# A decoder layer on eight cores: delta-weight products moved to the front, and the first query chunk projected in two-part arithmetic

## What was changed

`whole_query` goes away: query jobs 0 and 1 become `query(0)` and `query(1)`, in two-part arithmetic like the others, so ScalarE rounds the first chunk and VectorE and GpSimd each make half of its low part. `fold_delta` moves to stand directly behind the turning of the rows, and its chunk `wvT` is loaded second in place of sixth. ScalarE makes the high part of the rows before `x_whole`, which waits for the low part too. The lists of jobs of all engines are ordered anew from there to the start of the experts: among others `gather_rows` goes to the start of VectorE's list, `pick_rows` from the query stage to behind the last `row_max`, `key_gain` ahead of the Wo chunks, and the four `spread_rows` of GpSimd go later. "..." stands for the rest of the lists, which permute the same jobs.

```diff
-CHUNKS = ([("wq", g) for g in range(4)] + [("wk", 0), ("wvT", 0), ("wv", 0)] + [("wo", g) for g in range(4)]
+CHUNKS = ([("wq", 0), ("wvT", 0)] + [("wq", g) for g in range(1, 4)] + [("wk", 0), ("wv", 0)] + [("wo", g) for g in range(4)]
           + [("cwk", 0), ("ctx", 0), ("cwk", 1), ("cwq", 0), ("cwq", 1), ("fold", 0), ("fold", 1), ("cwq", 2), ("cwq", 3)]
           + [("fold", j) for j in range(2, 8)])
 ATTN = ([("wq", g) for g in range(4)] + [("wvT", 0), ("wk", 0), ("wv", 0)] + [("wo", g) for g in range(4)] + [("cwq", g) for g in range(4)]
@@ -46,7 +46,7 @@
 CHUNK = {c: i for i, c in enumerate(CHUNKS)}
 CHUNK_COLS = {"fold": 768, "ctx": 512}
 STAGES, LASTING = 8, 4
-SPLITS = [c for c in CHUNKS if c[0] not in ("wvT", "fold") and c != ("wq", 0)]
+SPLITS = [c for c in CHUNKS if c[0] not in ("wvT", "fold")]
 SPLIT = {c: i for i, c in enumerate(SPLITS)}
 
 SLOT_OF_CHUNK = {("wq", 0): 0, ("wq", 1): 1, ("wq", 2): 2, ("wq", 3): 3, ("wk", 0): 4, ("wvT", 0): 5, ("wv", 0): 6, ("wo", 0): 7, ("wo", 1): 0,
@@ -57,7 +57,7 @@
 STAGED_BEFORE = [STAGE_OF[:c].count(STAGE_OF[c]) for c in range(len(CHUNKS))]
 
 
-LOWS_DVE = [(("wq", 1), 0), (("wq", 2), 0), (("wq", 3), 0), (("wk", 0), 0), (("wk", 0), 1), (("wv", 0), 0), (("wo", 0), 0), (("wo", 0), 1), (("wo", 1), 0),
+LOWS_DVE = [(("wq", 0), 0), (("wq", 1), 0), (("wq", 2), 0), (("wq", 3), 0), (("wk", 0), 0), (("wk", 0), 1), (("wv", 0), 0), (("wo", 0), 0), (("wo", 0), 1), (("wo", 1), 0),
             (("wo", 1), 1), (("wo", 2), 0), (("wo", 2), 1), (("wo", 3), 0), (("cwk", 0), 0), (("ctx", 0), 0), (("ctx", 0), 1)]
 LOWS_POOL = [(c, i) for c in SPLITS for i in range(2) if (c, i) not in LOWS_DVE]
 LAST_LOW_DVE = {c: max([LOWS_DVE.index(x) + 1 for x in LOWS_DVE if x[0] == c], default=0) for c in SPLITS}
@@ -78,8 +78,8 @@
 
 START_JOBS = ([("rows1", 0)] + [("q", i) for i in range(8)] + [("k", 0), ("k", 1), ("v", 0), ("v", 1)])
 JOBS = START_JOBS + [
-    ("fold", 0), ("fold", 1), ("fold", 2), ("fold", 3), ITEMS[0], ("fold", 4), ("fold", 5), ("fold", 6), ITEMS[1], ITEMS[2], ("fold", 7), ("rows2", 0),
-    ITEMS[3], ITEMS[4], ITEMS[5], ITEMS[6], ITEMS[7], ("rows2", 1), ITEMS[8], ITEMS[9], ITEMS[10], ITEMS[11], ITEMS[12], ITEMS[13], ITEMS[14],
+    ("fold", 0), ("fold", 1), ("fold", 2), ITEMS[0], ("fold", 3), ("fold", 4), ("fold", 5), ("fold", 6), ITEMS[1], ITEMS[2], ("fold", 7), ("rows2", 0),
+    ITEMS[3], ITEMS[4], ITEMS[5], ITEMS[6], ITEMS[7], ITEMS[8], ("rows2", 1), ITEMS[9], ITEMS[10], ITEMS[11], ITEMS[12], ITEMS[13], ITEMS[14],
     ITEMS[15], ("rows3", 0), ("rows3", 1)]
 JOB = {j: i for i, j in enumerate(JOBS)}
 TWO_PARTS = {j: i for i, j in enumerate([j for j in JOBS if j[0] in ("rows1", "rows2", "rows3", "v", "fold")])}
@@ -359,8 +359,6 @@
                     name, g = chunk
                     if name == "wvT":
                         sp.wait_ge(sem["vd_folded"], 1)
-                    elif chunk == ("wq", 0):
-                        sp.wait_ge(sem["job_done"], JOB[("q", 1)] + 1)
                     elif name == "fold":
                         sp.wait_ge(sem["job_done"], JOB[("fold", g)] + 1)
                     else:
@@ -463,13 +461,13 @@
                 nc.gpsimd.memset(s["neghalf"][:], -0.5).then_inc(sem["consts_set"], 1)
                 nc.gpsimd.memset(s["wgd_wide"][:], 0.0).then_inc(sem["wide_zero"], 1)
                 pool.wait_ge(sem["consts_set"], 1)
-                first_norms(), low("wq", 1), low("wq", 2), widen_gates(), low("wq", 3), low("wv", 0), low("wo", 3), low("cwk", 0), normalise(0)
-                low("cwk", 1), item_norm(0), normalise(1), low("cwq", 0), normalise(2), item_norm(1), normalise(3), normalise(4), item_norm(2)
...
-                item_norm(11), normalise(10), item_norm(12), normalise(11), spread_rows(0), item_norm(13), item_norm(14), normalise(12)
-                gate_up_low(0), spread_rows(1), item_norm(15), normalise(13), normalise(14), norm(4), spread_rows(2), normalise(15), normalise(16)
-                spread_rows(3), router_low(), norm(5), gate_up_low(1)
+                first_norms(), widen_gates(), low("wq", 0), low("wq", 1), low("wq", 2), low("wq", 3), low("wv", 0), low("wo", 3), low("cwk", 0)
+                normalise(0), item_norm(0), normalise(1), low("cwk", 1), normalise(2), low("cwq", 0), normalise(3), normalise(4), item_norm(1)
...
+                item_norm(15), router_low(), normalise(13), normalise(14), spread_rows(0), norm(4), normalise(15), normalise(16), spread_rows(1)
+                norm(5), spread_rows(2), gate_up_low(1), spread_rows(3)
 
                 for d in range(2, DUOS):
                     gate_up_low(d)
@@ -493,7 +491,7 @@
 
                 def whole_rows():
 
-                    act.wait_ge(sem["job_done"], JOB[("rows1", 0)] + 1)
+                    job_taken(act, ("rows1", 0))
                     nc.scalar.activation(s["x_whole"][:].rearrange("p k n -> p (k n)"), job_source(("rows1", 0)), ACT.Copy).then_inc(sem["x_whole_ready"], 1)
 
                 def turned(r):
@@ -592,20 +590,20 @@
                 nc.scalar.preload_act_table(ACT.Exp)
 
 
-                whole_rows(), job("rows1", 0), high(("wq", 1)), job("q", 0), high(("wq", 2)), job("q", 1), job("q", 2), high(("wq", 3)), job("q", 3)
-                job("q", 4), high(("wk", 0)), job("q", 5), high(("wv", 0)), high(("wo", 0)), job("q", 6), job("q", 7), high(("wo", 1))
-                high(("wo", 2)), high(("wo", 3)), gate_exp(), job("k", 0), high(("cwk", 0)), high(("ctx", 0)), job("k", 1), high(("cwk", 1))
...
+                high(("wq", 0)), job("rows1", 0), whole_rows(), high(("wq", 1)), job("q", 0), high(("wq", 2)), job("q", 1), high(("wq", 3))
+                job("q", 2), job("q", 3), high(("wk", 0)), job("q", 4), high(("wv", 0)), job("q", 5), high(("wo", 0)), job("q", 6), high(("wo", 1))
+                job("q", 7), high(("wo", 2)), high(("wo", 3)), job("k", 0), high(("cwk", 0)), high(("ctx", 0)), gate_exp(), job("k", 1), job("v", 0)
...
 
                 for i in range(LAG, DUOS + 1):
                     silu(i)
@@ -829,21 +827,21 @@
                     dve.wait_ge(sem["chain"], 7)
                     nc.vector.tensor_tensor(s["madd"][:], s["bias0"][:], s["keep_neg"][:], ALU.add).then_inc(sem["chain"], 1)
 
-                stats(0), stats(1), moments(0), moments(1), rows(0), rows(1), job("rows1", 0), low("wq", 1), low("wq", 2), low("wq", 3), pick_rows()
-                low("wk", 0), low("wv", 0), take_delta(), low("wo", 0), gather_rows(), low("wo", 1), take_parts(), low("wo", 2), clamp_gates()
-                key_biases(), low("wo", 3), low("cwk", 0), low("ctx", 0), mask(0), row_max(0), job("v", 0), job("v", 1), mask(1), invert(0)
-                row_max(1), job("fold", 0), row_max(2), invert(1), sums(0), job("fold", 1), p_lo(0), row_max(3), key_gain(), job("fold", 2), scale(0)
...
+                stats(0), moments(0), gather_rows(), stats(1), moments(1), rows(0), rows(1), job("rows1", 0), low("wq", 0), low("wq", 1), low("wq", 2)
+                low("wq", 3), low("wk", 0), low("wv", 0), take_delta(), key_gain(), low("wo", 0), low("wo", 1), take_parts(), low("wo", 2)
+                clamp_gates(), low("wo", 3), key_biases(), low("cwk", 0), low("ctx", 0), mask(0), row_max(0), job("v", 0), row_max(1), job("v", 1)
...
+                pick_rows(), stats(4), p_lo(14), moments(4), invert(15), rows(4), o_lo(13), p_lo(15), job("rows3", 0), p_lo(16), o_lo(14)
...
 
                 for i in range(LAG, DUOS + 1):
                     product(i)
@@ -899,23 +897,13 @@
                 def query(i):
                     def wanted():
                         job_taken(pe, ("rows1", 0))
+                        if i == 1:
+                            pe.wait_ge(sem["x_whole_ready"], 1)
                         if i % 2 == 0:
                             pe.wait_ge(sem["w_lo_dve"], LOWS_DVE.index((("wq", i // 2), 0)) + 1)
                         else:
                             pe.wait_ge(sem["w_lo_pool"], LOWS_POOL.index((("wq", i // 2), 1)) + 1)
                     project_heads("q", i, s["wq"], wanted)
-
-                def whole_query(i):
-
-                    chunk_loaded(pe, ("wq", 0))
-                    pe.wait_ge(sem["x_whole_ready"], 1)
-                    bank_free(("q", i))
-                    w = stage(("wq", 0)).rearrange("p (k n) -> p k n", k=KT)
-                    for j in range(2):
-                        for kt in range(KT):
-                            mm = nc.tensor.matmul(job_bank(("q", i))[:, j * TOK:(j + 1) * TOK], w[:, kt, (2 * i + j) * HD:(2 * i + j + 1) * HD], s["x_whole"][:, kt, :],
-                                                  start=(kt == 0), stop=(kt == KT - 1), skip_group_check=True)
-                    mm.then_inc(sem["job_done"], 1)
 
                 def key(i):
                     project_heads("k", i, [w[:, 0:1] for w in s["wkv"]], lambda: split_low_ready(pe, ("wk", 0)))
@@ -1174,19 +1163,19 @@
```

(76 more changed lines are left out.)

4 lines of the change are left out of this document (removed).

## The program it belongs to

```python
def attention(h, Wq, Wk, Wv, Wg, Wd, Wo):          # 16 query heads, 4 key heads, head width 128
    q_flat, k_flat, v_flat = h @ Wq, h @ Wk, h @ Wv
    gate  = q_flat @ Wg
    delta = v_flat @ Wd
    bias = (sigmoid(gate) * delta).transpose(0, 2, 1)
    allowed = causal & (bias > 0)
    logits = where(allowed, q @ k.T * HD ** -0.5 + bias, lowest)
    return softmax(logits) @ v @ Wo
x = x + attention(layernorm(x), ...)
x = x + cross_attention(layernorm(x), ctx_1024, ...)
h = x
return x + sum_over_top8(weight_e * (silu(h @ gate_e) * (h @ up_e)) @ down_e) + sigmoid(h @ w) * shared(h)
```

## Where the time went without the edit

| | |
|---|---|
| time, median of 3 runs | 215.11 us (214.8 to 215.3) |
| the profiled execution's own time | 215.29 us |
| its span, slowest core | 213.1 us (cores 211.3 to 213.1) |
| PE busy | 198.4 us, 93% |
| PEld (weight loads) busy | 183.6 us, 86% |
| DVE busy | 149.4 us, 70% |
| ACT busy | 134.5 us, 63% |
| POOL busy | 108.9 us, 51% |
| DMA moved | 26.20 MB, mean 123 GB/s |
| chain that ended last | PE 75%, DVE 16%, ACT 3%, DMA 2% |

### Its profile

One profiled execution on the slowest core, in us unless ns is written; L12 is line 12 of the kernel. 1 busy time (PEld: TensorE's weight loads), 2 busy tenths in 40 slices (PEclk: granted clock), 3 DMA queues, 4 the chain that ended last, 5 costly groups with the idle time before them and its releaser, 6 DMA issues.

```text
span 213.1 us, 4104 instructions; the slowest of 8 cores (211.3 to 213.1 us)
## 1 busy us (share of the span) xinstructions
PE 198.4 (93%) x1469; PEld 183.6 (86%) x1469; DVE 149.4 (70%) x293; ACT 134.5 (63%) x312; POOL 108.9 (51%) x99
## 2 busy tenths in 40 slices
PE   0499998999999899999999998999999999999994
PEld 0389977888898688888899998999999999999993
DVE  0423679999998784888878877757777675566643
ACT  2336659897888757589998753575546546655420
POOL 1155323387167187464867444648545645577400
PEclk9999999999999999999999999999999999999999
DMA  5999785854220000650004399716845641000001
GB/s 139 309 318 280 238 205 193 230 196 148 77 74 0 0 3 0 117 193 3 3 0 136 78 277 284 249 27 185 247 155 148 166 132 51 0 3 0 5 0 49
DMA packets 7492, 26.20 MB, mean 123 GB/s; under 512 B 1072, under 2 KB 1968, under 8 KB 7472
## 3 DMA queue, kind: packets, MB, share of 16 engines
q1 hardware_dynamic: 7184, 25.83, 41.0%
q10 hardware_dynamic: 288, 0.11, 0.2%
HBM read 25.67 MB, written 0.26 MB: 122 GB/s over the span
## 4 chain that ended last, share of the span: by engine, by line
PE 75%; DVE 16%; ACT 3%; DMA 2%; issue 1%; POOL 1%; DVEq 0%; ACTq 0%; POOLq 0%
PE bank L111 19%; PE bank L113 19%; PE bank L112 19%; PE bank L997 4%; PE bank L916 3%; PE bank L1081 3%; PE bank L1011 3%; DMA s_X<-x 2%; DVE s_woL L650 2%; PE bank L1141 2%; ACT s_probs L515 2%; DVE s_nmax L679 1%; PE bank L970 1%; DVE s_sums L709 1%; DVE s_stats L632 1%
## 5 line engine op out<-in xcount | busy, mean ns | idle before, releaser
L424 POOL TENSOR_TENSOR s_probs<-s_probs,s_rinv 128x512 f32<-128x512 f32 (+1 forms) x17 | 16.8, 991 | 23.4 <-DVE s_rinv L683 23.4
L765 DVE TENSOR_TENSOR s_act<-bank,s_silu 128x512 f32<-128x512 f32 x16 | 11.0, 688 | 15.5 <-PE bank L113 15.5
L430 POOL TENSOR_TENSOR s_item_rstd<-s_item_var,s_neghalf 128x4 f32<-128x4 f32 x16 | 16.1, 1010 | 11.0 <-DVE s_item_var L711 10.6
L111 PE MATMUL bank<-s_wdnH,s_innerL 128*128 128x256 f32 x64 | 18.2, 284 | 0.0
L112 PE MATMUL bank<-s_wdnL,s_innerH 128*128 128x256 f32 x64 | 18.1, 283 | 0.0
L113 PE MATMUL bank<-s_wdnH,s_innerH 128*128 128x256 f32 x64 | 18.1, 283 | 0.0
L585 ACT ACTIVATE s_innerH<-bank 128x512 fp32r<-128x512 f32 x16 | 9.5, 595 | 13.6 <-DVE bank L775 13.6
L578 ACT ACTIVATE s_silu<-bank 128x512 f32<-128x512 f32 x16 | 9.5, 596 | 12.7 <-PE bank L113 12.6
L758 DVE TENSOR_TENSOR s_wdnL<-s_raw,s_wdnH 128x512 fp32r<-128x512 f32 x16 | 15.4, 965 | 2.4 <-ACT s_wdnH L561 2.4
L440 POOL TENSOR_TENSOR s_wgu3L<-s_raw,s_wgu3H 128x512 fp32r<-128x512 f32 x8 | 11.2, 1422 | 8.7 <-ACT s_wgu3H L554 8.7
L440 POOL TENSOR_TENSOR s_wgu0L<-s_raw,s_wgu0H 128x512 fp32r<-128x512 f32 x8 | 11.1, 1411 | 7.5 <-ACT s_wgu0H L554 7.5
(11 more groups left out here) (239 smaller groups left out, 779.6 us busy)
## 6 DMA issues: line engine op xcount, KB each, us to landing
s_raw<-experts SPq DMA_DIRECT2D x16, 768.0 KB, 5.7
s_stage<-attn SPq DMA_DIRECT2D x17, 512.0 KB, 7.9
s_stage<-fold SPq DMA_DIRECT2D x8, 384.0 KB, 3.6
s_X<-x SPq DMA_DIRECT2D x1, 256.0 KB, 4.1
s_stage<-ctx SPq DMA_DIRECT2D x1, 256.0 KB, 2.9
s_raw<-shared SPq DMA_DIRECT2D x1, 256.0 KB, 2.9
out<-s_X SPq DMA_DIRECT2D x2, 128.0 KB, 2.1
s_router<-router SPq DMA_DIRECT2D x1, 66.0 KB, 1.9
```

The lines of the kernel that those rows point to most:

```text
L111: nc.tensor.matmul(out, ll, rh, start=start, stop=False, skip_group_check=True)
L424: nc.gpsimd.tensor_tensor(probs, probs, unit_slot("rinv", u)[:, heads_of(i)].unsqueeze(2).to_broadcast(list(probs.shape)), ALU.mult).then_ ...
L430: nc.gpsimd.tensor_tensor(item_slot("item_rstd", r), item_slot("item_var", r), s["neghalf"][:], ALU.pow).then_inc(sem["item_rstd_ready"], 1)
L765: nc.vector.tensor_tensor(s["act"][:, d % ACT_RING, :], up_ps[d % 2][:], s["silu"][:, d % PAIRED, :], ALU.mult).then_inc(sem["act_ready"], 1)
```

## Expected

TensorE was taken to bound the changed stretch: 3.5 us from the split plus 1.7 from moving fold_delta, less 1.3 for later queries and 0.2 for gather_rows, made 3.7 us earlier; forecast 211.4 us, range 209.9 to 213.6.

## Timing with the edit

The kernel now needs 1.4% more time.

The changed kernel took 218.2 us (median of four executions, 217.59 to 218.88; 218.64 is the median with the fifth, of 236.8 us) against 215.3 us before (median of 5), ratio 1.0136 with a 95% interval of 1.0094 to 1.0179: about 2.9 us slower. The profiled execution has spans of 213.7 to 216.7 us (before: 211.3 to 213.1). A span runs from the first to the last instruction of a core; the time is about 2.2 us more than that of the slowest core.

What follows compares the result with a forecast made beforehand.

Steps and rivals of the forecast that it cites:

- The sum at the start: From turned rows to last query: split, moved delta products, later query start and gather_rows together bring 3.7 us earlier.
- The 0.2 us that it set aside: Start of the kernel: gather_rows ahead of the first norm may cost another 0.2 us.
- The value of the split: Query jobs 0 and 1: 24 products at 0.12 us, 2.9 us, replace 6.38 us unrounded, 3.5 us less.
- The cost of a later start: First query product: queries start at about 10.8 us in place of 9.5, costing 1.3 us.
- the gap: TensorE's idle time behind the turned rows, 8.8 to about 10.6 us: fold_delta fits there, taking 1.7 us out from later.
- the supply: Query chunks: parts keep up, high part 1.06 us and GpSimd's half low part 1.79, against 2.9 of products per chunk.
- The lists: New order of the engines' job lists: nothing on average, with 1 us either way.
- the danger: Later pick_rows and spread_rows delay second norm and experts by over 1 us, VectorE's stretch swallowing the gain: 215.8 us; slower 0.06.
- VectorE's full stretch: Behind the queries VectorE is busy 12.29 of 12.70 us; the whole of it was expected to move up.
- the middle: After VectorE's stretch TensorE is busy for 38.56 of 40 us, so what arrives earlier stays earlier.

Runs made afterwards that it cites:

- the one exchange in VectorE's list undone: Changed kernel with choose_end(1) ahead of product(0) again in VectorE's list: 216.78 us, ratio 1.0072 to the kernel before.
- the new lists alone: Changed kernel with the old start (jobs 0 and 1 unrounded, delta products between jobs 6 and 7, old load order): 216.51 us, ratio 1.0073.
- idle products ahead of the old start: Kernel before, plus 6 products of the identity with itself before the rows are turned and 1 behind: 214.71 us, one execution.
- the split alone: Changed kernel with fold_delta back between query jobs 6 and 7 and loads in the old order, first chunk still split: 217.33 us, ratio 1.0109.
- the move alone: Changed kernel with query jobs 0 and 1 unrounded again, behind the moved delta products, wvT loaded second: 218.52 us, ratio 1.0176.
- idle products ahead of the changed start: Changed kernel plus 6 products of the identity with itself before the rows are turned and 4 behind: 217.94 us, one execution.

## Review

### Why the prediction was wrong

**There are two causes of about equal size. The change moves and splits work at the start, where TensorE runs at its lower clock and the work takes up to twice the time that the prediction gave it (the moved delta products 3.6 us, not 1.7; the 24 split products 4.2 to 5.3 us, not 2.9), and a reordered list of VectorE makes TensorE wait 1.6 us at the start of the experts.** The changed kernel is 1.36% slower (2.9 us). With its new lists but the old start it is 0.73% slower (1.6 us), and with the one exchange in VectorE's list undone 0.72%. So about 1.3 us are the start and about 1.4 are that exchange, each to within about 1 us by the intervals. The profiled executions agree: against the new lists with the old start the gates start 2.1 us later (27.3 against 25.2, medians of the cores), and against the kernel before the new lists win 0.7 us in the middle and lose 1.8 behind the first silu.

*The sum at the start.* The prediction had the queries start 1.3 us later, at 10.8, and the stretch behind that start 5.2 us shorter (3.5 for the split, 1.7 for the delta products). Measured, as medians of the cores, they start 4.5 us later, at 13.35, and the stretch is 2.7 us shorter. The 0.2 us that it set aside for `gather_rows` ahead of the first norm may be the 0.4 us by which the first query product comes later with the new lists alone (9.2 against 8.8).

*The value of the split was mis-sized.* The prediction took 6.38 us of unrounded products off and put 24 split products at a spacing of 0.12 us in their place, 3.5 us less. But 6.38 us was measured mostly at 1.2 GHz, at the very start of TensorE's work, and 0.12 us at 2.4 GHz, later. In the changed kernel the first products come 0.21 us apart, up to 15.9 to 20.7 us depending on the core, and the first 24 of them take 4.2 to 5.3 us. With idle products ahead of the old start, five cores ran the unrounded products in 3.7 us, against 2.9 for 24 split ones at 0.12 us: like for like the gain is roughly 1.3 us low (6.4 against 24 times 0.213) or 0.8 high, not 3.5. The sign to see was in the chain of waits before: sixteen records of 256 columns in 6.38 us, 0.40 us each, and the next products at 0.12 us.

*The cost of a later start was right in kind, but is not paid back.* The queries can't start before the chunk's high and low parts and the rows' low part are there. With the split alone, on the new lists, they started at 10.3 to 11.5 us in place of 9.1 to 9.8, 2.0 us later in the median, and that eats more than the 1.3 us: the gates start 1.7 us later and the time goes from 1.0073 to 1.0109 of before.

*The delta products don't fit in the gap.* They were to run from 8.8 to 10.6, in 1.7 us, in idle time. They start when their chunk, the turned value weights, lands, at 9.5 to 11.1 us, after a wait of 0.4 to 2.6 us for it, and take 3.6 us at the lower clock, twice what they took between the last query jobs. So the queries start at 13.0 to 14.6 and not at 10.8. The stretch at the lower clock of the products behind them is no shorter for it: with the move alone the unrounded products still took 5.2 to 6.7 us, the gates start 2.5 us later, and the time is 1.0176 of before. Split and move together cost about 2.1 us at the gates (27.3 against 25.2), less than the move alone: the 24 split products take 4.2 to 5.3 us there.

*That the clock and not the supply sets the start is shown within one execution.* With idle products ahead of the changed start, four cores reached the higher clock by their delta products (one of them fell back for 3.5 us, with a granted clock of 0.50) and ended at 210.4 to 212.6 us; four stayed low until 18.3 to 19.1 and ended at 215.4 to 215.8. One of the first four started its delta products 0.3 us after one of the last four and reached the gates 3.3 us before it. These are spans; with the 2.2 us between span and time, eight cores like the first four would give about 214.8 us by their slowest, and 212.6 by their fastest. So even with the higher clock the changed kernel would not reach the predicted 211.4 us, and the idle products didn't bring it on every core. The Trainium skill ("TensorE: Matmul & The Clock Gate", section "Wait — 56ns, not 53.3ns?") gives the spacing of back-to-back products as the columns divided by 1.2 GHz when the array is cold. An estimate from that for 256 columns is 213 ns; the trace's 0.213 us agrees.

*The lists were taken as nothing on average, with 1 us either way.* They alone cost 1.6 us. In the middle they are a gain of 0.7 us from the gates to the first silu. At the experts VectorE's list has the first expert's product in the midst of the second half's choice; it waits 1.58 us there for the silu, TensorE waits 1.6 us for the weights, and the tail grows from 75.6 to 77.4 us. With the choice finished first the kernel came to 1.0072 of before. The late `pick_rows` and `spread_rows`, which the prediction named as the danger, are in no wait of TensorE; but GpSimd is busy almost without a break through the whole of the second choice, and there three operations of VectorE took 0.7 to 1.3 us in place of 0.2 to 0.3. With the choice finished first that is what still separates the cores: the tail is 75.5 to 75.8 us where the last of these operations took 0.28 us, and 76.6 to 77.0 where it took 1.4.

*What held*: VectorE's full stretch did move with what came before it, and the middle stayed bound by TensorE. A change of the start comes out whole at the end: with the new lists the first silu follows the gates by 110.5 us, in the median of the cores of each of the five other kernels measured with them too, for gates that start anywhere from 22.6 to 28.9 us.

What stays open: why some cores leave the lower clock 3 us after their first query product and others 6, in the same execution; and why ten idle products brought only four cores of eight to the higher clock before the delta products, and one of these fell back.

### What to carry to other kernels

Before taking a duration from one place of a trace to another, compare the spacing of products of one shape in both: at the start of this kernel TensorE's work took 1.8 to 1.9 times as long (0.213 against 0.12 us, 3.57 against 1.90), so time saved there, or work moved there from later, has another price. Moving work into an idle gap at the start is only free if its data has landed and it fits at its price there: here the chunk landed 0.7 to 2.3 us later than the 8.8 us of the forecast. In a long fixed list, look for a job that waits for another engine in the midst of a chain that a third engine needs.

### What was not expected of the hardware

The granted clock stands at 1.00 in windows in which products come 0.213 us apart as in windows with 0.12; the step is to be seen in the counts (7 against 11 records in 1 us) alone. Only on the core that fell back after idle products does it stand at 0.50 beside the same spacing of 0.21, so the 1.00 ahead of the first step can't be read as the higher level. The time of the step differs between cores of one execution by up to 4.8 us (15.9 to 20.7) with starts of the delta products only 1.6 us apart (9.5 to 11.1), and in the execution with idle products by over 8 us (before 11.1 to 19.1).

Three of VectorE's small operations (128x64) in the choice of experts took 1.31, 0.73 and 1.32 us in the changed kernel, where the same ones took 0.23, 0.25 and 0.29 before; others, as the sum of a row, took 0.22 both times. GpSimd's timelines, after and then before:

```profile
138.34 2.55 POOL L438 TENSOR_TENSOR s_wgu2L<-s_raw,s_wgu2H 128x512 fp32r<-128x512 f32 x2
141.02 2.81 POOL L438 TENSOR_TENSOR s_wgu3L<-s_raw,s_wgu3H 128x512 fp32r<-128x512 f32 x2
143.90 2.51 POOL L438 TENSOR_TENSOR s_wgu0L<-s_raw,s_wgu0H 128x512 fp32r<-128x512 f32 x2
```

```profile
134.28 2.55 POOL L440 TENSOR_TENSOR s_wgu2L<-s_raw,s_wgu2H 128x512 fp32r<-128x512 f32 x2
139.06 2.54 POOL L440 TENSOR_TENSOR s_wgu3L<-s_raw,s_wgu3H 128x512 fp32r<-128x512 f32 x2 [2.23 <-ACT s_wgu3H L554]
```

The long ones fall in GpSimd's busy time, the short ones (136.95 to 138.24) in the gap from 136.8 to 139.1; one small operation before the gap, at 135.85, took 1.06 us too. With the choice finished first the two engines trade the time: where both start an operation within 0.05 us, either VectorE's took 1.41 us and GpSimd's two 2.53, or VectorE's took 0.28 and GpSimd's 3.09. That GpSimd's work and these operations hold each other up is what the rows suggest; a run with GpSimd idle there was not made.
